# Token lists of an expert-choice layer built four experts at a time, among the units of the experts before them

**Profiler page.** How to read it: one execution, slowest core, us unless ns; L and a number is a source line. 1 busy time by engine, 2 the same in 40 slices (tenths; PEclk the granted TensorE clock), 3 DMA queues, 4 the chain that set the end, 5 groups by cost and what they waited for, 6 DMA issues and landing times. The chain is left out here.

```text
span 4728.2 us, 132690 instructions
## 1 busy us (share of the span) xinstructions
PE 3129.6 (66%) x51577; PEld 2513.4 (53%) x51577; DVE 2299.5 (49%) x5549; ACT 1481.0 (31%) x3576; POOL 1722.5 (36%) x1636
## 2 busy tenths in 40 slices
PE   8699999970079907877877878876413236555554
PEld 8577777760079904555555555555412135444443
DVE  3466666666444475433333333336447899511110
ACT  0255555530034405333333333336100036311111
POOL 0244444404756501222222222220000035588887
PEclk9799999985589955777677776778855566678887
DMA  9400000002122242000000000003540000133333
GB/s 302 170 0 0 0 0 0 0 1 73 53 65 72 67 118 68 4 4 4 4 4 4 4 4 4 4 4 92 165 61 0 0 0 0 28 61 58 58 58 46
DMA packets 228282, 196.40 MB, mean 42 GB/s; under 512 B 70352, under 2 KB 197840, under 8 KB 226480
## 3 DMA queue, kind: packets, MB, share of 16 engines
q1 hardware_dynamic: 154192, 128.84, 9.4%
q0 software_dynamic: 50752, 46.50, 4.9%
q10 hardware_dynamic: 22944, 14.81, 1.1%
HBM read 110.33 MB, written 79.67 MB: 40 GB/s over the span
## 5 line engine op out<-in xcount | busy, mean ns | idle before, releaser
L1300 POOL TENSOR_TENSOR at_pr<-at_pr,at_inv 128x640 f32<-128x640 f32 x128 | 162.4, 1269 | 886.0 <-DVE at_inv L1519 886.0
L1437 ACT ACTIVATE at_pt<-at_bank 128x160 f32<-128x160 f32 x512 | 156.5, 306 | 931.4 <-PE at_bank L1359 931.4
L1359 PE MATMUL at_bank<-at_wv,at_xw 128*128 128x128 f32 x1024 | 334.4, 420 | 45.1 <-DVE wide_turned_rows L1527 44.3
L2173 PE MATMUL ffn_up<-ffn_xt,ffn_wu 128*128 128x324 f32 (+1 forms) x384 | 191.7, 659 | 240.2 <-DVE ffn_xt L2231 192.7
L2142 POOL DMA_INDIRECT out_dram<-ffn_y,ffn_at x192 | 304.7, 1587 | 63.6 <-issue 58.1
L2241 DVE TENSOR_TENSOR ffn_y<-ffn_yps,ffn_x 108x384 f32<-108x384 f32 x64 | 35.7, 557 | 527.4 <-DMA out_dram<-ffn_y,ffn_at 513.2
L1345 PE MATMUL at_bank<-at_kx,at_qm 32*32 32x30 f32 x16384 | 213.8, 202 | 109.5 <-issue 107.3
L1365 PE MATMUL at_bank<-at_pt,at_vb 32*32 32x40 f32 x16384 | 226.1, 240 | 72.8 <-issue 72.5
L1345 PEld LDWEIGHTS at_bank<-at_kx,at_qm 32*32 32x32 f32 x16384 | 183.2, 115 | 143.6 <-issue 119.4
L1365 PEld LDWEIGHTS at_bank<-at_pt,at_vb 32*32 32x32 f32 x16384 | 142.8, 120 | 213.4 <-issue 212.7
L2208 ACT ACTIVATE ffn_hid<-ffn_up,ffn_wu 128x324 f32<-128x324 f32 (+1 forms) x192 | 101.1, 529 | 490.3 <-PE ffn_up L2173 489.8
(11 more groups left out here) (286 smaller groups left out, 8213.3 us busy)
## 6 DMA issues: line engine op xcount, KB each, us to landing
tok_x<-in_patches_dram SPq DMA_DIRECT2D x98, 384.0 KB, 3.8
sorted_rows<-wide_turned_rows SPq DMA_DIRECT2D x11, 1056.0 KB, 14.3
ffn_x<-sorted_rows SPq DMA_DIRECT2D x88, 132.0 KB, 2.1
add_y<-token_out SPq DMA_DIRECT2D x18, 576.0 KB, 4.2
h_keep<-front_h SPq DMA_DIRECT2D x6, 1728.0 KB, 15.1
out_dram<-back_h ACTq DMA_DIRECT2D x6, 1728.0 KB, 16.0
expert_rows<-lg_xn SPq DMA_DIRECT2D x54, 192.0 KB, 2.1
ffn_wd<-in_ffn_wd_dram SPq DMA_DIRECT2D x32, 192.0 KB, 3.0
```

What stands on the lines that cost most here:

```text
L1300: pool.tensor_tensor(part, part, inv[:, :, j0:j0 + SB].unsqueeze(3).broadcast_to([P, 2, SB, WIN]), ALU.mult).then_inc(weighted, 1)
L1359: pe.matmul(V[n % 2], xw[u][:, GW * n:GW * (n + 1), :], wv[:, :], start=True, stop=True).then_inc(turned, 1)
L1437: act.activation(pt[n % GW][:, :, :, :].rearrange("p h a q -> p a h q"), PT[n % 2][:, :, :, 0:HOP], ACT.Copy).then_inc(turned_in, 1)
L2173: pe.matmul(up[c_ % 2][0:M, m, 0:N], wu[v % 2][:, m * P:m * P + M], xt[c_ % 2][:, :], start=True, stop=True).then_inc(upped, 1)
```

**Starting point.**

- median of three runs: 4739.81 us (4737.41 to 4746.02)
- profiled execution: time, span: 4729.94 us, 4728.2 us
- busy share PE, VectorE, ScalarE, GpSimd: 66%, 49%, 31%, 36%
- scatter of results (GpSimd, line 2142), 192 issues: 304.7 us, 1587 ns each
- gather of rows (GpSimd, line 2127), 192 issues: 195.6 us, 1019 ns each
- list products (TensorE, line 1986), 1,296 matmuls: 156.7 us
- finish of a unit (VectorE, line 2241), 64 times: 35.7 us, 557 ns each
- granted TensorE clock, 3870 to 4110 us (lists): 0.65
- granted TensorE clock, 4300 to 4500 us (units): 0.82

**Computes.**

```python
h = xf @ W_router + b_router
Sm = jax.nn.softmax(h, axis=-1)
G_ek, idx_ek = jax.lax.top_k(Sm.T, k)
tokens = xf[idx_ek]
tok_g = tokens.reshape(NUM_GROUPS, GROUP_SIZE, k, H)
up = jnp.einsum('gjkh,ghf->gjkf', tok_g, W_up) + b_up[:, None, None, :]
act = jax.nn.silu(up).reshape(E, k, D_FF)
Eout = jnp.einsum('ekf,efh->ekh', act, W_down) + b_down[:, None, :]
weighted = G_ek[..., None] * Eout
y = jnp.zeros((bs, H), dtype=x.dtype).at[idx_ek.reshape(-1)].add(weighted.reshape(-1, H))
```

**Modification.**

`list_tokens` and `list_rows` go. The lists are built inside `expert_choice_ffn`, one group of four experts at a time, each in six chunks of 27 token columns. Group 0's list is built ahead of the units; chunks 2 to 5 of the next group's list stand in units 0 to 3 of a group, its way through DRAM in units 3 to 5, and chunks 0 and 1 of the group after that in units 6 and 7. GpSimd no longer multiplies marks: ScalarE does one product, VectorE the other. The gather runs three units ahead, not five. The PSUM banks are divided anew: four for widening instead of six, and one each for the list and for its transposed rows. TensorE narrows the unit before ahead of transposing the next.

```diff
-def list_tokens(nc, slot, lists):
...
-def list_rows(nc, c, lists, index):
...
-def expert_choice_ffn(nc, c, index, rows, out):
-
-
-
-
+def expert_choice_ffn(nc, c, slot, lists, rows, out):
     H3 = NC // 2
     N = H3 * RC
     UPG = 2 * GE
-    XB = UPG
+    AHEAD = 3
+    UPB = 4
+    GROUPS = NE1 // GE
+    NCH = 6
+    FB = HALF // NCH
+    IDX = GE * NC
+    CHUNKS = {0: (2,), 1: (3,), 2: (4,), 3: (5,)}
+    EARLY = {6: (0,), 7: (1,)}
...
-        up = [s.ps(f"up{u}", [P, D1C, 512]) for u in range(2)]
+
+        iota16, iota41, nf32 = s.sb("iota16", [P, HI]), s.sb("iota41", [P, LO]), s.sb("nf32", [P, HALF])
+        d16, d41, nf = s.sb("d16", [P, HI, GE], BF16), s.sb("d41", [P, LO, GE], BF16), s.sb("nf", [P, HALF], BF16)
+        np_ = s.sb("np", [P, 1])
+        si, hi_i = s.sb("si", [P, HALF, GE], I32), s.sb("hi_i", [P, HALF, GE], I32)
+        hi, lo = s.sb("hi", [P, HALF, GE], BF16), s.sb("lo", [P, HALF, GE], BF16)
+        hot = [s.sb(f"hot{u}", [P, FB, HI, GE], BF16) for u in range(2)]
+        left = [s.sb(f"left{u}", [P, FB, 2, HI * GE], BF16) for u in range(2)]
+        right = [s.sb(f"right{u}", [P, FB, LO, GE], BF16) for u in range(2)]
+        found = s.sb("found", [P, GE, LO])
+        q, f = s.sb("q", [IDX, RC]), s.sb("f", [P, RC])
+        qi, odd = s.sb("qi", [IDX, RC], I32), s.sb("odd", [IDX, RC], I32)
+        index = s.sb("index", [P, IDX], U32)
+
+        up = [s.ps(f"up{u}", [P, 512]) for u in range(UPB)]
         xps, yps = s.ps("xps", [P, 512]), s.ps("yps", [P, 512])
+        acc, ips = s.ps("acc", [P, 512]), s.ps("ips", [P, 512])
...
+        def chunks(i, c_):
+            for k in CHUNKS.get(c_, ()) if group(i + 1) else ():
+                yield i + 1, k
+            for k in EARLY.get(c_, ()) if group(i + 2) else ():
+                yield i + 2, k
...
+            def store(g):
+                sp.wait_ge(found_in, g + 1)
+                for a in range(2):
+                    for e in range(GE):
+                        r0 = a * HI * GE
+                        dst = lists[a, bass.ds(GE * g + e, 1), :].rearrange("o (d l) -> (o d) l", l=LO)
+                        sp.dma_start(dst, found[r0 + e:r0 + HI * GE:GE, e, :]).then_inc(stored, 16)
+                sp.wait_ge(stored, 16 * 2 * GE * (g + 1))
+                for a, t in enumerate((q[0:IDX, :], f[0:IDX, :])):
+                    for e in range(GE):
+                        src = lists[a, bass.ds(GE * g + e, 1), 0:CAP].rearrange("o (n r) -> (o n) r", r=RC)
+                        sp.dma_start(t[e * NC:(e + 1) * NC, :], src).then_inc(loaded, 16)
+
             def one(i, c_):
-                if c_ % 2:
-                    return
-                v = c_ // 2
-                u = v % 2
-                wait_for(sp, downed, UPG * i + c_ - 2)
-                sp.dma_start(wu[u][:, :], c["ffn1_wu"][bass.ds(i * P, P), :]).then_inc(w_in[u], 16)
-                sp.dma_start(wd[u][:, :], c["ffn1_wd"][bass.ds((i * GE + v) * P, P), :]).then_inc(w_in[u], 16)
+                if c_ % 2 == 0:
+                    v = c_ // 2
+                    u = v % 2
+                    wait_for(sp, downed, UPG * i + c_ - 2)
+                    sp.dma_start(wu[u][:, :], c["ffn1_wu"][bass.ds(i * P, P), :]).then_inc(w_in[u], 16)
+                    sp.dma_start(wd[u][:, :], c["ffn1_wd"][bass.ds((i * GE + v) * P, P), :]).then_inc(w_in[u], 16)
+                if c_ == 3 and group(i + 1):
+                    store(i + 1)
+            store(0)
...
             run(sp, one)
...
-                nxt = unit(i, c_, XB - 3)
+                nxt = unit(i, c_, AHEAD)
...
+            def collect(g, k):
+                n = NCH * g + k
+                pe.wait_ge(left_in, n + 1)
+                pe.wait_ge(owner_in, n + 1)
+                pe.wait_ge(right_in, n + 1)
+                if k == 0:
+                    wait_for(pe, found_in, g)
+                for b in range(FB):
+                    last = pe.matmul(acc[:, 0:GE * LO], left[k % 2][:, b, :, :].rearrange("p a k -> p (a k)"),
+                                     right[k % 2][:, b, :, :], start=(k == 0 and b == 0),
+                                     stop=(k == NCH - 1 and b == FB - 1))
+                last.then_inc(product, 1)
+
+            def turn_index(g):
+                pe.wait_ge(numbered, 6 * (g + 1))
+                pe.transpose(ips[0:RC, 0:P], f[:, :], c["ident"][:, :]).then_inc(index_ps, 1)
...
                 nxt, before = unit(i, c_, 1), unit(i, c_, -1)
+                if before:
+                    narrow(*before)
                 if nxt:
                     turn(*nxt)
-                if before:
-                    narrow(*before)
-
+                for g, k in chunks(i, c_):
+                    collect(g, k)
+                if c_ == 4 and group(i + 1):
+                    turn_index(i + 1)
+
+            for k in range(NCH):
+                collect(0, k)
+            turn_index(0)
+            for k in range(2):
+                collect(1, k)
...
+            def own(g, k):
+                n = NCH * g + k
+                act.wait_ge(hot_in, n + 1)
+                wait_for(act, product, n - 1)
+                act.activation(left[k % 2][:, :, 0, :], hot[k % 2][:, :, :, :].rearrange("p f d e -> p f (d e)"),
+                               ACT.Copy, scale=np_[:, 0:1]).then_inc(owner_in, 1)
...
+                for g, n in chunks(i, c_):
+                    own(g, n)
...
+            def divide(g):
+                base = slot[:, bass.ds(GE * g, HALF * NE1 - NE1 + GE)]
+                own = bass.AP(tensor=base.tensor, offset=base.offset, ap=[list(base.ap[0]), [NE1, HALF], [1, GE]])
+                dve.tensor_scalar(si[:, :, :], own, 1599.0, None, ALU.mult).then_inc(split, 1)
+                dve.wait_ge(split, 4 * g + 1)
+                dve.tensor_scalar(hi_i[:, :, :], si[:, :, :], 16, None, ALU.logical_shift_right).then_inc(split, 1)
+                dve.wait_ge(split, 4 * g + 2)
+                dve.tensor_copy(hi[:, :, :], hi_i[:, :, :]).then_inc(split, 1)
+                dve.scalar_tensor_tensor(out=lo[:, :, :], in0=hi_i[:, :, :], scalar=-float(LO), in1=own,
+                                         op0=ALU.mult, op1=ALU.add).then_inc(split, 1)
+                dve.wait_ge(split, 4 * g + 4)
+            def mark(g, k):
+                n, u = NCH * g + k, k % 2
+                if k == 0:
+                    divide(g)
+                part = slice(k * FB, (k + 1) * FB)
+                wait_for(dve, owner_in, n - 1)
+                wait_for(dve, left_in, n - 1)
+                dve.tensor_tensor(hot[u][:, :, :, :], hi[:, part, :].unsqueeze(2).broadcast_to([P, FB, HI, GE]),
+                                  d16[:, :, :].unsqueeze(1).broadcast_to([P, FB, HI, GE]), ALU.is_equal).then_inc(hot_in, 1)
+                wait_for(dve, product, n - 1)
+                dve.tensor_tensor(right[u][:, :, :, :], lo[:, part, :].unsqueeze(2).broadcast_to([P, FB, LO, GE]),
+                                  d41[:, :, :].unsqueeze(1).broadcast_to([P, FB, LO, GE]), ALU.is_equal).then_inc(right_in, 1)
+                dve.wait_ge(hot_in, n + 1)
+                dve.tensor_tensor(left[u][:, :, 1, :], hot[u][:, :, :, :].rearrange("p f d e -> p f (d e)"),
+                                  nf[:, part].unsqueeze(2).broadcast_to([P, FB, HI * GE]), ALU.mult).then_inc(left_in, 1)
+            def gather_found(g):
+                dve.wait_ge(product, NCH * (g + 1))
+                wait_for(dve, stored, 16 * 2 * GE * g)
+                dve.tensor_copy(found[:, :, :].rearrange("p e l -> p l e"),
+                                acc[:, 0:GE * LO].rearrange("p (l e) -> p l e", e=GE)).then_inc(found_in, 1)
+            def number(g):
+                count = [6 * g]
+                def link(ins):
+                    count[0] = count[0] + 1
+                    ins.then_inc(numbered, 1)
+                    dve.wait_ge(numbered, count[0])
+                dve.wait_ge(loaded, 32 * GE * (g + 1))
+                wait_for(dve, index_ps, g)
+                link(dve.tensor_copy(qi[:, :], q[:, :]))
+                link(dve.tensor_scalar(odd[:, :], qi[:, :], 1, None, ALU.bitwise_and))
+                link(dve.tensor_scalar(qi[:, :], qi[:, :], 1, None, ALU.logical_shift_right))
+                link(dve.tensor_copy(q[:, :], odd[:, :]))
+                link(dve.scalar_tensor_tensor(out=f[0:IDX, :], in0=f[0:IDX, :], scalar=float(B), in1=qi[:, :],
+                                              op0=ALU.mult, op1=ALU.add))
+                link(dve.scalar_tensor_tensor(out=f[0:IDX, :], in0=q[:, :], scalar=float(HALF * B), in1=f[0:IDX, :],
+                                              op0=ALU.mult, op1=ALU.add))
+            def keep_index(g):
+                dve.wait_ge(index_ps, g + 1)
+                dve.wait_ge(index_in, H3 * UPG * g) if not isinstance(g, int) or g else None
+                dve.tensor_copy(index[0:RC, :], ips[0:RC, 0:IDX]).then_inc(listed, 1)
```

(173 more changed lines are left out.)

**Estimate beforehand.** A closed ring through TensorE and VectorE was to bound units with a chunk. The layer's 347 + 324 + 119 + 14 + 77 = 881 us is 251 more; less 227 saved, 24 us lost: 4765 us, between 4650 and 4860.

**Outcome.** The kernel needs nearly the same time, 0.45% more.

The changed kernel took 4762.72 us (median; 4757.51 to 4765.35), the kernel before 4740.27 us beside it. The ratio is 1.0045, with a 95% interval of 1.0032 to 1.0058.

What follows compares the result with a forecast made beforehand.

Steps and rivals of the forecast that it cites:

- closed ring: In units with a chunk, marks, 27 products, widening, narrowing and finish follow without overlap: over 14 us a unit, not 9.8.
- The list stage: Ahead of the units only group 0's list remains: estimated at 56 us, which saves 227 us.
- The expert layer: The 64 units after the first list: 347 + 324 + 119 + 14 + 77 = 881 us, 251 more than before.
- The step that failed: GpSimd's gathers and scatters take 7.8 us a unit, 9.6 with six issue gaps; the other lists were meant to hide there.
- Widening, narrowing and finish: TensorE and VectorE work in each unit: 0.52 a widening matmul, 2.4 narrowing, 0.7 finish and indices; 6.2 us, 56 times 347.
- The marks: VectorE's 1728, 4428 and 1728 elements per chunk: 7 us at the old rates, taken as 4.8 without a GpSimd multiply beside.
- the 27 matmuls: TensorE's list products for each chunk: 27 x 0.121 = 3.3 us.
- The rest of a group: In seven groups, 17 us each of TensorE waiting behind the list, 119 in all, plus 14 to split slots.
- the last group: Final group of the expert layer: 77 us in the layer's sum.
- The wait for weights behind the list: Ahead of unit 4 in seven groups: 5.09 stores, 2 to land, 5 loads, 4 weights, 1 to number; 17 us.
- The forecast's way to a faster kernel: TensorE at full clock throughout the ring, 4.4 instead of 6.2 us a unit, 2.4 instead of 3.3 a chunk: 4630 us.

**Why the prediction was right.**

The forecast was 24 us slower, at 4765 us; measured were 22.5 us and 4762.72. The main cause is that a unit that carries a chunk of list work lasts 13.6 us instead of 9.6 (7.8 of gathers and scatters on GpSimd and six gaps of 0.3): the chunk's marks, its matmuls, the next unit's widening, the narrowing and VectorE's finish follow each other in a closed ring. Forty such units cost 40 x 4.0 = 160 us. The weights queued behind a list cost 99 us: GpSimd stands for 14.00 to 15.38 us in six groups and 11.07 in the seventh. Together that is 259 us, and so much longer did the first 56 units take (792.3 us from the first gather to their last finish, against 533.3). The last group, which carries no list, took 92.0 us instead of 97.1; the layer lost 254 us, against 230 saved ahead of it.

- The list stage was to shrink to 56 us. It took 52.7 (3823.34 to 3876.01 us) instead of 282.7.
- The expert layer was to take 881 us. It took 884.3 us instead of 630.3.
- The closed ring is shown by two runs. With the marks' constant operands in PSUM, GpSimd's gathers and scatters were as short as in the kernel before (1020 and 1611 ns), but the marks took 8.5 us instead of 5.3, and every unit with a chunk became 3.4 us longer: 4905.95 us. With one of a unit's three scatters left out, the units with a chunk stayed at 13.5 to 13.7 us, and GpSimd only waited longer for finished units, 154.5 us instead of 90.9.
- The step that failed: GpSimd's gathers and scatters were taken to cost 9.6 us a unit as before, beside the list work. The changed kernel's trace has them at 656.4 us instead of 500.3, since a gather that meets VectorE's marks takes 5.0 us instead of 1.0. That makes GpSimd's own unit 13.6 us, a second limit as long as the ring. It did not change the sum, because the ring was there anyway; it would have misled whoever then shortened the ring. That was tried: with the matmuls of a chunk one unit later and TensorE kept busy by spare matmuls, the ring fell to 10.6 us, but the kernel still took 4726.97 us. Only with a scatter left out as well did it fall to 4635.83 us.
- Several terms were off and offset each other. Widening, narrowing and finish were priced at 6.2 us from the mean of the kernel before, and took 4.7, at the full clock: 84 us too much over 56 units. The marks took 5.3 us instead of 4.8, the 27 matmuls 3.65 instead of 3.3: 36 us too little over 40 chunks. The rest of a group was to be 19 us (17 of stall, 2 of splitting slots), and is 112.65 - 8 x 4.7 - 6 x 9.0 = 21: 14 us too little over seven groups. Most of the other 37 us lies at the two ends of the layer, where the first unit was finished only 25.8 us behind the first gather, and the last group took 92.0 us instead of 77. That the ring and the wait were read rightly is no luck; that the sum of the layer came within 3 us is.
- The wait for weights behind the list was priced at 17 us a group with all that belongs to it; in a group in the middle of the layer TensorE waited 13.67 us and GpSimd 14.00. With the weights issued ahead of the list the kernel took 4719.55 us against 4736.71 of the kernel before, 40 us better than the change as made. The rest of that wait came back as VectorE's wait for the list, 6.1 us in a group.
- The forecast's way to a faster kernel was TensorE at its full clock throughout, with 4630 us. Its premise held by half: widening and narrowing were at full clock, the list matmuls ahead of them at half. But even a ring at full clock would not give that time: with TensorE kept busy the ring was shorter still, 10.6 us, and GpSimd held the kernel at 4726.97 us.

**What to carry to other kernels.**

Before work is hidden beside a bound stage, follow its semaphores once round: engines with idle time help only if the new work does not stand in one chain with the old. Price the bound engine again as well, with its new neighbours; here it was slowed from 9.6 to 13.6 us a unit by instructions of another engine. And in a queue that issues in order, what is needed next goes ahead of what waits.
